# The final LayerNorm run inside the slice-attention stage

### What does this kernel compute?

```python
        for i in range(DEPTH):
            ...
            h = h + (y @ fc2_w[i] + fc2_b[i])
        return layernorm(h, norm_w, norm_b)
...
    h = _L0_tok_ref(...)
    h = jnp.concatenate([jnp.broadcast_to(cls_tok, ...), h], axis=1)
    h = h + _L0_attn_ref(_layernorm(h, axis=-1), ...)   # slice attention
    h = h + _L0_ffn_ref(_layernorm(h, axis=-1), ...)    # gated experts
```

### What was edited?

The stage of the final norm is gone as a loop of its own. Its steps are put into the slice stage's step p: statistics of pair p + 8, shift and normalising of p + 7, weight and bias of p + 6. The statistics of the final norm (pair p + 8) and of the slice norm (pair p + 4) share one step of mean and variance, one epsilon addition and one power over 8 columns. The normalised rows go to a tile of their own (fzt) instead of x1e. The slice stage begins eight steps ahead of pair 0; the late weights are waited for at step -6 and their products are taken out of PSUM at step -4. TensorE's program is unchanged. Eight steps at each end are unrolled.

```diff
+        fzt = lb("fzt", [TT, 2, 2, 2, DIM])
+        def inside(p):
+            return not isinstance(p, int) or 0 <= p < NPAIR
+
+        def window(p):
+            if not inside(p + 4) and not inside(p + 8):
+                return None
+            return slice(0 if inside(p + 4) else 4, 8 if inside(p + 8) else 4)
@@ GpSimd
+            def both_rstd(p, b):
+                s = p + 8
+                part = window(p)
+                pool.wait_ge(norm_var_eps, START + s + 1)
+                if inside(p + 2):
+                    pool.wait_ge(sl_normed, START + s - 5)
+                if inside(p + 6):
+                    pool.wait_ge(fin_normed, START + s - 1)
+                nc.gpsimd.tensor_tensor(nrstd[:, b, part], nve[:, b, part], half8[:, part], ALU.pow).then_inc(norm_rstd, 1)
             def last_weight(p, b):
                 pool.wait_ge(fin_normed, START + p + 1)
-                four = x1e[:, b, :, 0:DIM].rearrange("p (i t) d -> p i t d", i=2)
-                nc.gpsimd.tensor_tensor(four, four, wnorm[:, :, :].unsqueeze(1).to_broadcast([TT, 2, 2, DIM]),
+                nc.gpsimd.tensor_tensor(fzt[:, b, :, :, :], fzt[:, b, :, :, :], wnorm[:, :, :].unsqueeze(1).to_broadcast([TT, 2, 2, DIM]),
                                         ALU.mult).then_inc(fin_weighted, 1)
-            for p in range(-3, 1):
-                last_step(p, p % 2, lambda k: p + k >= 0)
-            with pool.Fori(0, NPAIR // 2 - 2) as r:
-                for b in (1, 0):
-                    last_step(2 * r + 2 - b, b, lambda k: True)
-            last_step(NPAIR - 3, 1, lambda k: k < 3)
-            last_step(NPAIR - 2, 0, lambda k: k < 2)
+                if inside(f):
+                    pool.wait_ge(sl_normed, START + f + 1)
+                    nc.gpsimd.tensor_tensor(H[:, ds(f * 4, 4), :], H[:, ds(f * 4, 4), :],
+                                            borow[:, :].unsqueeze(1).to_broadcast([TT, 4, DIM]), ALU.add).then_inc(sl_bias_in, 1)
+                    pool.wait_ge(sl_max, START + f + 1)
+                    nc.gpsimd.tensor_tensor(lv, lv, gmx[:, :].unsqueeze(2).to_broadcast([TT, 4 * SH, SM]),
+                                            ALU.subtract).then_inc(sl_shifted, 1)
+                if inside(p + 6):
+                    last_weight(p + 6, b)
+                if inside(f):
+                    pool.wait_ge(sl_sum_inverted, START + f + 1)
+                    nc.gpsimd.tensor_tensor(lv, lv, grec[:, :].unsqueeze(2).to_broadcast([TT, 4 * SH, SM]),
+                                            ALU.mult).then_inc(sl_weights, 1)
+                if window(p):
+                    both_rstd(p, b)
+            for p in range(-8, 0):
+                slice_step(p, p % 2)
@@ VectorE
+            def weight_start():
+                dve.wait_ge(w_in, 16 * 16)
+                nc.vector.reciprocal(rtemp[:, :], rtemp[:, :])
+                nc.vector.tensor_copy(bxw[:, :, :], bx[:, :].unsqueeze(2).to_broadcast([SD, SH, TT])).then_inc(w_dv, 1)
+
+            def both_stats(p, b):
+                s = p + 8
+                part = window(p)
+                dve.wait_ge(norm_meanvar, START + s - 1)
+                if inside(p + 4):
+                    dve.wait_ge(fin_done, START + p + 5)
+                    for t in range(4):
+                        last = nc.vector.bn_stats(nst[:, b, t, :], H[:, ds((p + 4) * 4 + t, 1), :].rearrange("p a d -> p (a d)"))
+                if inside(p + 8):
+                    for t in range(4):
+                        last = nc.vector.bn_stats(nst[:, b, 4 + t, :], H[:, ds((p + 8) * 4 + t, 1), :].rearrange("p a d -> p (a d)"))
+                last.then_inc(norm_stats, 1)
+                if inside(p + 2):
+                    dve.wait_ge(sl_normed, START + s - 5)
+                if inside(p + 6):
+                    dve.wait_ge(fin_shift, START + s - 1)
+                dve.wait_ge(norm_stats, START + s + 1)
                 nc.vector.memset(spare3[:, b:b + 1], 0.0)
-                for t in range(4):
-                    last = nc.vector.bn_aggr(mv[:, b, t, :], bnst[:, b, t, :])
-                last.then_inc(fin_meanvar, 1)
-
-            def last_eps(p, b):
-                dve.wait_ge(fin_meanvar, START + p + 1)
-                dve.wait_ge(fin_rstd, START + p - 1)
-                nc.vector.tensor_scalar(ve[:, b, :], mv[:, b, :, 1], EPS, None, ALU.add).then_inc(fin_var_eps, 1)
+                for t in range(part.start, part.stop):
+                    last = nc.vector.bn_aggr(nmv[:, b, t, :], nst[:, b, t, :])
+                last.then_inc(norm_meanvar, 1)
+                dve.wait_ge(norm_rstd, START + s - 1)
+                dve.wait_ge(norm_meanvar, START + s + 1)
+                nc.vector.tensor_scalar(nve[:, b, part], nmv[:, b, part, 1], EPS, None, ALU.add).then_inc(norm_var_eps, 1)
 
             def last_shift(p, b):
-                dve.wait_ge(fin_rstd, START + p + 1)
+                dve.wait_ge(norm_rstd, START + p + 1)
                 dve.wait_ge(fin_normed, START + p - 1)
-                nc.vector.scalar_tensor_tensor(out=fshift[:, b, :], in0=mv[:, b, :, 0], scalar=-1.0, in1=rstd[:, b, :],
+                nc.vector.scalar_tensor_tensor(out=fshift[:, b, :], in0=nmv[:, b, 4:8, 0], scalar=-1.0, in1=nrstd[:, b, 4:8],
                                                op0=ALU.mult, op1=ALU.mult).then_inc(fin_shift, 1)
 
             def last_bias(p, b):
                 dve.wait_ge(fin_weighted, START + p + 1)
-                nc.vector.tensor_tensor(H[:, ds(p * 4, 4), :].rearrange("p (i t) d -> p i t d", i=2),
-                                        x1e[:, b, :, 0:DIM].rearrange("p (i t) d -> p i t d", i=2),
+                nc.vector.tensor_tensor(H[:, ds(p * 4, 4), :].rearrange("p (i t) d -> p i t d", i=2), fzt[:, b, :, :, :],
                                         bnorm[:, :, :].unsqueeze(1).to_broadcast([TT, 2, 2, DIM]),
                                         ALU.add).then_inc(fin_done, 1)
...
             def first_b(p, b):
 
                 dve.wait_ge(sl_normedT, START + p - 1)
                 dve.wait_ge(sl_sums, START + p - 1)
-                norm_out(p, b, x1e[:, b], sl_rstd, sl_normed)
+                dve.wait_ge(norm_rstd, START + p + 5)
+                for t in range(4):
+                    last = nc.vector.tensor_scalar(x1e[:, b, t, 0:DIM], H[:, ds(p * 4 + t, 1), :].rearrange("p a d -> p (a d)"),
+                                                   nmv[:, b, t, 0:1], nrstd[:, b, t:t + 1], ALU.subtract, ALU.mult)
+                last.then_inc(sl_normed, 1)
...
-
+            def slice_step(p, b):
+
+                T, S, F, Z = inside(p), inside(p + 1), inside(p + 2), inside(p + 3)
                 if F:
                     first_c(p + 2, b)
                 if S:
@@ -1180,28 +1168,31 @@
                     third_b(p)
                 if S:
                     second_b(p + 1)
+                if inside(p + 7):
+                    last_shift(p + 7, 1 - b)
                 if Z:
                     first_b(p + 3, 1 - b)
                 if F:
                     first_d(p + 2, b)
+                if inside(p + 6):
+                    last_bias(p + 6, b)
                 if T:
                     third_c(p)
                 if S:
                     second_c(p + 1)
-                if A:
-                    first_a(p + 4, b)
-            first_a(0, 0)
-            first_b(0, 0)
-            first_a(1, 1)
-            slice_step(-2, 0, T=False, S=False)
-            slice_step(-1, 1, T=False)
-            with dve.Fori(0, NPAIR // 2 - 2) as r:
+                if window(p):
+                    both_stats(p, b)
+            for p in range(-8, 0):
+                if p == -6:
+                    weight_start()
+                if p == -4:
+                    weight_products()
+                slice_step(p, p % 2)
+            with dve.Fori(0, NPAIR // 2 - 4) as r:
                 for b in (0, 1):
                     slice_step(2 * r + b, b)
-            slice_step(NPAIR - 4, 0, A=False)
-            slice_step(NPAIR - 3, 1, Z=False, A=False)
-            slice_step(NPAIR - 2, 0, F=False, Z=False, A=False)
-            slice_step(NPAIR - 1, 1, S=False, F=False, Z=False, A=False)
+            for p in range(NPAIR - 8, NPAIR):
+                slice_step(p, p % 2)
             dve.wait_ge(sl_added, START + NPAIR)
@@ ScalarE
                 act.wait_ge(fin_shift, START + p + 1)
                 act.wait_ge(fin_done, START + p - 1)
                 for t in range(4):
-                    last = nc.scalar.activation(x1e[:, b, t, 0:DIM], H[:, ds(p * 4 + t, 1), :].rearrange("p a d -> p (a d)"),
-                                                ACT.Identity, bias=fshift[:, b, t:t + 1], scale=rstd[:, b, t:t + 1])
+                    last = nc.scalar.activation(fzt[:, b, t // 2, t % 2, :], H[:, ds(p * 4 + t, 1), :].rearrange("p a d -> p (a d)"),
```

(96 more changed lines are left out.)

### Where does the old version spend its time?

The page is one execution under the profiler, slowest core; times in us unless marked ns, Lnnn a source line. Parts: engine busy times, 40 slices in busy tenths (PEclk is TensorE's granted clock), DMA queues, the critical chain, the costliest instruction groups (busy, mean ns, idle before and its releaser), DMA issues.

```text
span 6527.7 us, 206765 instructions
## 1 busy us (share of the span) xinstructions
PE 6207.1 (95%) x61266; PEld 5002.7 (77%) x61266; DVE 5362.0 (82%) x17428; ACT 4583.9 (70%) x9664; POOL 2314.3 (35%) x2000
## 2 busy tenths in 40 slices
PE   8999999999999999999999999999999944999989
PEld 8977777777777777877777777777777733888855
DVE  2288888877888888888888877888888788888865
ACT  2277777776777777777777777777777764555564
POOL 0122222255222222632222236222222676555532
PEclk9999999999999999999999999999999976999989
DMA  8744444402444443044444411444444000000002
GB/s 252 248 137 128 128 131 128 127 3 70 128 129 131 128 130 85 0 114 131 128 128 132 128 42 28 134 132 128 128 132 117 0 13 0 0 0 0 0 18 65
DMA packets 561797, 617.08 MB, mean 95 GB/s; under 512 B 86708, under 2 KB 511792, under 8 KB 561648
## 3 DMA queue, kind: packets, MB, share of 16 engines
q1 hardware_dynamic: 561650, 615.31, 33.6%
HBM read 394.32 MB, written 220.60 MB: 94 GB/s over the span
## 4 chain that ended last, share of the span: by engine, by line
PE 91%; issue 3%; DVE 3%; ACT 1%; POOL 1%; POOLq 0%; DVEq 0%; ACTq 0%
PE ps L1686 14%; PE ps L1661 14%; PE ps L1701 13%; PE ps L1849 7%; PE ps L1840 5%; PE ps L1595 4%; PE ps L1727 4%; PE ps L1633 3%; PE ps L1742 3%; PE ps L1628 3%; PE ps L1626 3%; PE ps L2028 2%; PE ps L1926 2%; PE ps L1939 2%; PE ps L1674 1%
## 5 line engine op out<-in xcount | busy, mean ns | idle before, releaser
L1336 ACT ACTIVATE U<-ps 99x396 f32<-99x396 f32 x4096 | 1996.3, 501 | 747.8 <-PE ps L1686 697.5
L808 DVE TENSOR_REDUCE mx<-ps 99x2 f32<-99x394 f32 x4096 | 2205.4, 562 | 225.5 <-PE ps L1661 194.5
L1686 PE MATMUL ps<-QK 112*99 112x198 f32 x8192 | 1575.4, 284 | 10.4 <-ACT QK L1326 6.7
L1661 PE MATMUL ps<-QK 96*99 96x198 f32 x8192 | 1572.9, 284 | 4.5 <-DVE mx L808 4.3
L544 POOL TENSOR_TENSOR arstd<-ave,half 99x4 f32<-99x4 f32 x256 | 260.9, 1019 | 2988.9 <-DVE ave L779 2988.9
L1661 PEld LDWEIGHTS ps<-QK 96*99 96x99 f32 x8192 | 1056.5, 167 | 327.8 <-issue 199.6
L1686 PEld LDWEIGHTS ps<-QK 112*99 112x99 f32 x8192 | 1042.1, 166 | 299.8 <-issue 144.3
L1701 PE MATMUL ps<-U 99*32 99x198 f32 (+1 forms) x16384 | 957.0, 339 | 0.2
L538 POOL TENSOR_TENSOR rstd<-ve,half 99x4 f32<-99x4 f32 x448 | 461.3, 1030 | 673.0 <-DVE ve L741 501.4
L1701 PEld LDWEIGHTS ps<-U 99*32 99x32 f32 (+1 forms) x16384 | 390.9, 109 | 217.9 <-ACT U L1336 2.1
L1849 PE MATMUL ps<-w,U 128*99 128x128 f32 x4096 | 489.7, 273 | 0.0
(11 more groups left out here) (190 smaller groups left out, 11210.6 us busy)
## 6 DMA issues: line engine op xcount, KB each, us to landing
parts_d<-parts SPq DMA_DIRECT2D x256, 792.0 KB, 3.3
QK<-parts_d SPq DMA_DIRECT2D x1536, 99.0 KB, 2.3
QK<-parts_d SPq DMA_DIRECT2D x3072, 49.5 KB, 2.1
U<-in_patches SPq DMA_DIRECT2D x128, 588.0 KB, 4.6
out_h<-H SPq DMA_DIRECT2D x128, 96.0 KB, 1.8
w<-in_fc_w SPq DMA_DIRECT2D x8, 128.0 KB
wqkv<-in_qkv_w SPq DMA_DIRECT2D x4, 192.0 KB
wc<-in_conv_w SPq DMA_DIRECT2D x1, 384.0 KB
```

Of the source, the lines that this page charges most:

```text
L808: nc.vector.reduce_max(mx[:, qt, 2 * t:2 * t + 2], bank(S_BANK + u % 2, TT, W2).rearrange("p (e m) -> p e m", e=2)[:, :, 0:VT], AX.X).then ...
L1336: nc.scalar.activation(PT[:, v, :], bank(T_BANK + v % 2, TT, W2), ACT.Exp, scale=SCALE).then_inc(probs_ready, 1)
L1661: last = nc.tensor.matmul(ps[0:TT, S_BANK + u % 2, e * NT:(e + 1) * NT], QK[0:96, b, t, 0, jj * NT + qt * TT:jj * NT + (qt + 1) * TT], QK[ ...
L1686: last = nc.tensor.matmul(ps[0:TT, T_BANK + v % 2, e * NT:(e + 1) * NT], QK[0:112, sb_, t, 1 + e, sj * NT + kt * TT:sj * NT + (kt + 1) * T ...
```

### What were the times without the change?

| what | value |
|---|---|
| median of three runs | 6529.19 us (6521.71 to 6531.81) |
| profiled execution, its own time and its span | 6529.77 us, 6527.7 us |
| PE busy over the span | 6207.1 us (95%) |
| DVE busy | 5362.0 us (82%) |
| ACT busy | 4583.9 us (70%) |
| POOL busy | 2314.3 us (35%) |
| chain that ended last | PE 91%, issue 3%, DVE 3%, ACT 1%, POOL 1% |
| last tower work to first slice logits | 5294.4 to 5475.1 us |
| slice stage, 5600 to 6200 us | PE 95%, DVE 89%, ACT 53%, POOL 51% busy |

### What was predicted before the run?

The prediction took VectorE to become the engine waited for in the slice step. From 6529 us it took 137 off, added 86 for longer steps and about 2 for unrolled code: 6480 us, 6452 to 6516 in 8 of 10 cases.

### Did it help?

New time over old: 0.9983, so close to no change.

The changed kernel takes 6514.34 us (median, 6510.29 to 6523.06), the kernel before 6526.6 us on the same chips: ratio 0.9983, 95% interval 0.9976 to 0.9991. That is 12 us faster, where 49 us had been forecast. The profiled execution has a span of 6515.5 us (before 6527.7).

What follows compares the result with a forecast made beforehand.

Steps and rivals of the forecast that it cites:

- The stage that goes would save 137 us, first logits at 5338 instead of 5475 us: Between tower and slice stage: most of 181 us of final norm goes; late weights, their products and copies stay; 137 us less.
- VectorE's sequence would set the step, and some 57 full steps carry the increase: Slice stage: VectorE becomes the one waited for; step about 13.5 us, 1.5 us more, over some 57 steps, 86 us.
- 2.2 us of work would be added: VectorE in each slice step: 2.4 us a pair in the norm stage, 2.2 us after sharing; busy from 10.65 to 12.85 us.
- VectorE's idle time would shrink from 1.35 to 0.6 us a step: Slice step: VectorE's waits for PE shrink as VectorE becomes the one waited for; of 1.35 us idle some 0.6 us stays.
- GpSimd's multiply is off the path, as GpSimd is under 70% busy: Slice step: GpSimd gets one more multiply, stays under 70% of the step and off the path.
- the way to slower: Slice stage: GpSimd and VectorE hinder each other, ScalarE delays copies; step 14.7 us, 154 us added, kernel 6546 us; slower: 0.08.
- ScalarE's four activations are off the path: Slice step: ScalarE gets 4 more activations of about 0.48 us, stays under 70% of the step and off the path.
- The longer unrolled code would cost about 2 us: Whole kernel: about 2 us added for longer unrolled code.

### Why was the prediction right in its direction and wrong in its size?

The forecast was 6480 us, 49 us less than the kernel before; measured were 12 us less. The main cause of the measured outcome: taking the final norm's own stage away saved 143 us, and putting its work into the slice stage lengthened the 63 steps by 130 us together, and its two ends by 6 us. A full step of the slice stage grew by 2.28 us, from 12.03 to 14.31. Of this, 0.96 us comes from VectorE being held behind the new GpSimd multiply by the norm's weight. The other 1.32 us is the added VectorE work: by the traces, 1.6 us more busy and 0.3 us less idle time a step. With that multiply moved to another place in GpSimd's order, the step fell from 14.31 to 13.35 us and the kernel to 6453.61 us, beside 6520.34 us before (ratio 0.9894, against 0.9983 for the change as it was made).

Step by step:

- *The stage that goes would save 137 us, first logits at 5338 instead of 5475 us.* Right, and a little low: 143.0 us, from 180.7 to 37.7 us. What stayed was, as foreseen, the wait for the late weights (9.78 us on VectorE) and for their products (3.65 us).
- *VectorE's sequence would set the step, and some 57 full steps carry the increase.* Right in the main: TensorE fell from 95% to 84% busy, and the increase of 130 us is 57 times 2.28 us. But 3.1 us of each step are not VectorE's alone, see below.
- *2.2 us of work would be added.* Too high for the work. With the multiply out of the way, VectorE is busy 12.26 us a step, 1.6 more than before; the added instructions are 0.77 us of statistics, 0.26 of aggregation, 0.58 of bias, 0.16 of shift. In the changed kernel as made it is busy 13.04 us, 2.4 more, near the 2.2 that was said, but 0.84 us of this is the hold. The 2.4 us a pair that were read from the norm stage contained some of the same hold: the shift took 585 ns there on average, and where it took 1.07 us it ended with GpSimd's multiply; it takes 154 ns with the multiply moved.
- *VectorE's idle time would shrink from 1.35 to 0.6 us a step.* Wrong. Without the hold it is still 1.09 us: two waits of 0.16 and 0.21 us for TensorE went, but 0.54 us ahead of Gs (the third phase's slice values divided by their softmax sum) and 0.27 us ahead of the slice logits stayed. The wait ahead of Gs comes from VectorE's own earlier result Tp (the weighted token sums), which TensorE transposes before it makes what Gs needs, so it doesn't shrink when VectorE becomes the slowest. With TensorE's order changed as well as the multiply moved, it fell to 0.08 us and the kernel took 6454.1 us, no less than with the multiply moved alone. Around it lies the chain of the softmax: VectorE's maximum, GpSimd's subtraction, ScalarE's exponential, VectorE's sum, with 3.1 us between maximum and sum. This error and the one before nearly cancel: the step without the hold is 13.35 us, where 13.5 had been said. That is luck.
- *GpSimd's multiply is off the path, as GpSimd is under 70% busy.* This is the step that failed, and it makes the size wrong: 0.96 us a step, some 55 us in all, which the sum put at nothing. GpSimd is 58% busy in the changed slice stage, so the share was forecast rightly and the conclusion from it was wrong. With the multiply cut to one column in its old place, so that it lasts 0.22 us instead of 1.28, the kernel took 6453.57 us. The busy share said nothing on it; what mattered is which VectorE instruction the multiply ran beside. The prediction had seen the sign of it, the shift of 585 ns beside a busy GpSimd, and kept it as the way to slower with a step of 14.7 us; it should have stood in the sum.
- *ScalarE's four activations are off the path.* Right for the kernel as made: the copies behind them (of the transposed attention probabilities) end at 5702.9 us in a step in which TensorE starts the value products that read them at 5705.0, behind the transposes of Tp. With the value products put first on TensorE, it did wait for these copies, 0.6 us a step.
- *The longer unrolled code would cost about 2 us.* Not measured by itself: the ends of the slice stage grew by 2.0 and 4.2 us.

The Trainium skill, page "SBUF — State Buffer", section "Who interferes with whom", says that a VectorE instruction in a two-port mode, or one with two SBUF inputs beside a GpSimd instruction that reads SBUF, is shut out for the whole length of the GpSimd instruction if that started first. It names tensor_scalar among the operations that can take a two-port mode. The trace agrees for the shift, which reads two SBUF tiles and ends with the multiply (1.20 us instead of 0.15). It agrees as well for the first normalising, a tensor_scalar from SBUF to SBUF, which ends within 0.1 us of the multiply (1.31 us instead of 0.34); that it runs in a two-port mode no run here shows. The product tok, with one input in PSUM, kept its 275 ns beside GpSimd's subtraction. By the same section the one that comes second loses whichever engine it is on. The trace agrees in direction: GpSimd's multiply by the reciprocal of the softmax sum takes 2250 ns where VectorE's bias addition of two SBUF tiles had begun 0.17 us ahead of it, and 1914 ns before the change, with an addition from PSUM beside it. It lost 0.34 us, less than the 0.47 to 0.49 us that the addition still ran.

### What carries over to other kernels?

When work is moved between stages, place GpSimd instructions by what VectorE does at that moment, not by how much GpSimd idles: here the same multiply was free beside a reduction and statistics, and cost 0.96 us a step beside a shift and a normalising. That is drawn from this one kernel. Look for a VectorE instruction of a few columns that takes as long as a GpSimd instruction; it is a wait that the profile counts as busy, and a duration taken from such a stage is no price for another. Before removing a wait, look for a longer chain around it: here 0.5 us of waiting lay inside a 3.1 us chain over two other engines, and removing them gained nothing.

### What did the runs show of the hardware?

- A VectorE instruction of 4 columns a partition (155 ns) took 1.20 us because it started 0.08 us behind a GpSimd multiply of 1.27 us. Arriving earlier didn't help: with TensorE's order changed, VectorE came to it 0.2 to 0.3 us sooner, the instruction took 241 ns and ended with GpSimd's subtraction of 1.91 us, the next one was held behind the multiply, and this instruction and the four normalisings together took 2.4 us a step instead of 2.1.
- GpSimd's power costs by the column: 1.02 us for 4 columns of 99 partitions, 1.65 us for 8. One power for both norms is thus 1.65 us instead of two of 1.02.
- In the changed kernel TensorE, 84% busy in the slice stage, didn't keep its full clock: the granted clock was 0.97 to 0.98 over stretches of 100 us, because in one step of five it fell to the lower of its two levels, 1.2 GHz (0.50 from 5619.5 to 5622.5 us, 1.00 before 5619 and behind 5623). TensorE had stood idle in every step before the transposes of Tp, for 1.24 to 2.08 us; it was 2.08 us in this one, but also in one in which the clock did not fall, so why it fell here is not shown. VectorE's wait ahead of Gs was 1.15 us in this step instead of 0.58. But the hold took correspondingly less (shift 0.34 us, normalisings 1.11), so that the stretch from gmx to gsum kept its 4.19 us. In the run with the multiply moved, at 86% busy, the granted clock was 1.00.
